# Narrow-head attentions with the first Q made in the score banks, and an expert search that counts by bf16 matmuls

**Profiler page.** How to read it: one execution, slowest core, us unless ns; L and a number is a source line. 1 busy time by engine, 2 the same in 40 slices (tenths; PEclk the granted TensorE clock), 3 DMA queues, 4 the chain that set the end, 5 groups by cost and what they waited for, 6 DMA issues and landing times. The chain is left out here.

```text
span 3111.4 us, 42687 instructions
## 1 busy us (share of the span) xinstructions
PE 2747.0 (88%) x14733; PEld 1646.2 (53%) x14780; DVE 1538.8 (49%) x3826; ACT 1143.3 (37%) x2197; POOL 1151.5 (37%) x860
## 2 busy tenths in 40 slices
PE   8999868999997799968899999629799999969997
PEld 5555432333333799932333333318655655659997
DVE  4222367878882211167688888261365555441111
ACT  1122322645555233203344455422154445323322
POOL 2000013122101333324677766323266565623332
PEclk9999987999997899978999999759799999979998
DMA  3000024333411799942423240342300000039996
GB/s 120 0 1 1 8 54 77 63 75 53 71 22 53 248 329 324 293 115 42 71 51 53 52 64 7 115 171 33 100 5 1 5 1 1 1 120 332 320 319 210
DMA packets 226226, 309.41 MB, mean 99 GB/s; under 512 B 33060, under 2 KB 176444, under 8 KB 226012
## 3 DMA queue, kind: packets, MB, share of 16 engines
q1 hardware_dynamic: 205516, 273.12, 31.0%
q0 software_dynamic: 20496, 33.57, 4.7%
HBM read 259.10 MB, written 46.66 MB: 98 GB/s over the span
## 5 line engine op out<-in xcount | busy, mean ns | idle before, releaser
L1442 DVE CUSTOM_DVE_ANT_0 PS<-PS,L2a_biasq 128x512 f32<-128x512 f32 x512 | 344.3, 716 | 71.0 <-PE PS L1241 64.3
L1365 ACT ACTIVATE L2a_ex<-PS 128x1024 f32<-128x1024 f32 x256 | 260.8, 1023 | 276.9 <-PE PS L1297 214.3
L1186 POOL TENSOR_TENSOR L2a_ex<-L2a_ex,L2a_keeps 128x1024 int32<-128x1024 int32 x128 | 300.3, 2353 | 165.8 <-ACT L2a_ex L1365 164.2
L1445 DVE TENSOR_REDUCE L1a_mx<-PS 128x1 f32<-128x512 f32 x512 | 326.0, 683 | 55.1 <-PE PS L1241 51.9
L3253 POOL TENSOR_SCALAR L3a_sm<-L3a_sm,L3a_rs 128x128 f32<-128x128 f32 (+3 forms) x256 | 273.7, 1090 | 192.4 <-DVE L3a_rs L3496 192.3
L1365 ACT ACTIVATE L1a_ex<-PS 128x1024 f32<-128x1024 f32 x256 | 254.4, 1023 | 236.9 <-PE PS L1294 236.0
L1241 PE MATMUL PS<-L2a_kst,L2a_qst 96*128 96x512 bf16 x512 | 189.2, 405 | 25.1 <-DVE L2a_mx L1442 19.3
L1241 PE MATMUL PS<-L1a_kst,L1a_qst 96*128 96x512 bf16 x512 | 185.7, 399 | 13.8 <-DMA L1a_qst<-L1a_q_parts 12.4
L1977 ACT ACTIVATE L1f_hT<-PS,L1f_b 128x128 f32<-128x128 f32 x312 | 89.0, 368 | 218.4 <-PE PS L1935 218.4
L1294 PE MATMUL PS<-L2a_qst,L2a_kst 99*128 99x512 bf16 x512 | 158.3, 391 | 4.3 <-DMA L2a_qst<-L2a_nT 4.2
L1977 ACT ACTIVATE L3f_hT<-PS,L3f_b 128x128 f32<-128x128 f32 x312 | 89.0, 368 | 191.3 <-PE PS L1935 191.3
(11 more groups left out here) (582 smaller groups left out, 4999.0 us busy)
## 6 DMA issues: line engine op xcount, KB each, us to landing
L1f_w<-in_L_ffn_w_dram SPq DMA_DIRECT2D x78, 1024.0 KB, 7.7
L3f_w<-in_L_ffn_expert_w_dram SPq DMA_DIRECT2D x78, 1024.0 KB, 8.0
L1a_kst<-L1a_k_parts SPq DMA_DIRECT2D x96, 128.0 KB, 4.5
L2a_kst<-L2a_k_parts SPq DMA_DIRECT2D x96, 128.0 KB, 4.4
L2f_w<-in_L_ffn_fc1s_dram SPq DMA_DIRECT2D x8, 1024.0 KB
L2f_w<-in_L_ffn_fc2s_dram SPq DMA_DIRECT2D x8, 1024.0 KB
L1a_k_parts<-L1a_parts SPq DMA_DIRECT2D x8, 768.0 KB, 3.5
L1a_qst<-L1a_q_parts SPq DMA_DIRECT2D x96, 64.0 KB, 5.2
```

Source lines behind the costliest of these rows:

```text
L1186: pool.tensor_tensor(e, e, keeps[:, u, None, :].broadcast_to([P, 2, S]), ALU.mult).then_inc(kept_s, 1)
L1365: act.activation(ex[:, n % NE, :], scores[w % 2], ACT.Exp, scale=scale).then_inc(s_exp, 1)
L1442: ins = dve.tensor_tensor_reduce(o, o, biasq[:, q, half * 512:(half + 1) * 512], 1.0, -3e38, ALU.add, ALU.max, mx[:, q, h, half:half + 1])
L1445: ins = dve.reduce_max(mx[:, q, h, half:half + 1], o, AX.X)
```

**Old kernel.**

| | before |
|---|---|
| time, median of 3 | 3114.84 us (3105.96 to 3115.15) |
| time of the profiled execution | 3113.09 us |
| its span | 3111.4 us |
| busy PE / DVE / ACT / POOL | 88% / 49% / 37% / 37% |
| granted TensorE clock, mean of the span | 0.926 |
| granted clock, 437 to 495 us (L1's attention opens) | 0.68 |
| granted clock, 1350 to 1418 us (L2's attention opens) | 0.65 |
| granted clock, 2012 to 2068 us (L2's expert search) | 0.50 |

**Reference program.**

```python
# L1: no mask, with biases.  L2: mask over (512, 1024), no biases.
qh, kh, vh = heads(ln(x) @ Wq), heads(ctx @ Wk), heads(ctx @ Wv)
attn = softmax(qh @ kh.T * scale)
x = x + (attn @ vh) @ Wo
# L2's experts
scores = softmax(xf @ gate_w.T)
vals, idx = top_k(scores.T, 256)
y = layernorm(xf[idx])
out = (gelu(y @ fc1 + b1) @ fc2 + b2) * vals
xf = xf.at[idx].add(out)
```

**Change tried.** In the attentions, the first batch's Q is made right after K's first half: TensorE turns the rows into two banks of the score area and makes Q in the two others; ScalarE copies both out, Q twice (once as f32, once as its high bf16 part), VectorE does the rest of the split, and SyncE stores it ahead of K's second half. Q gets a third pair of buffers in the tile of the exponentials. The second batch's K (all of it in L1, the first half in L2) is made ahead of the first search, split by GpSimd after the second batch's rows, and stored from another place in SyncE's queue: in L1 one such store stands ahead of the first maxima's rows. In the expert layer of L2 the comparison writes bf16 in two halves, the count over 16 tiles is summed by 16 matmuls with a bf16 matrix of ones, and two small operations become one.

```diff
--- before.py
+++ after.py
@@ -880,20 +880,21 @@
     UNITS = 16
     SLOTS = B * G
     NE = 8
-    USES = [n if n < 2 else 0 if masked else n % 2 for n in range(3 * B)]
+    USES = [n if n < 3 else 0 if masked else n % 2 for n in range(3 * B)]
     passed = K["passed"]
 
     def first_group(b):
         return G * (b - 1) - (1 if masked and b > 1 else 0)
 
     def has_chunk(s, n):
-        return [b for b in range(1, B) if first_group(b) == s - n]
+        return [b for b in range(2, B) if first_group(b) == s - n]
 
     first, script, visits = [], [], {}
     for m in range(DT):
-        first += [("k", 0, m, h) for h in range(2)] + [("split", m)]
-    first += [("xT", 0, f) for f in range(DT)] + [("q", 0, m) for m in range(DT)] + [("split", 2)]
-    first += [("v", 0, 0, 0), ("v", 0, 0, 1), ("stats",)] + [("max", 0, i) for i in range(NMAX)] + [("negate", 0), ("neg", 0)]
+        first += [("k", 0, m, h) for h in range(2)] + [("split", m)] + ([("queries",)] if m == 0 else [])
+    first += [("v", 0, 0, 0), ("v", 0, 0, 1), ("stats",)]
+    first += [("k", 1, m, h) for m in range(1 if masked else DT) for h in range(2)]
+    first += [("max", 0, i) for i in range(NMAX)] + [("negate", 0), ("neg", 0)]
     for f in range(NMAX * (SLOTS - 1)):
         s, i = 1 + f // NMAX, f % NMAX
         w = f // 3 if f < 33 else 11 + (f - 33) // 2
@@ -902,6 +903,11 @@
             script += [(w, 0, ("negate", s)), (w + 1, 2, ("neg", s))]
     for b in range(1, B):
         start = UNITS * first_group(b)
+        if b == 1:
+            script += [(start + 2 + h, 2, ("k", b, m, h)) for m in range(1, DT) if masked for h in range(2)]
+            script += [(start + 4 + f, 2, ("xT", b, f)) for f in range(DT)]
+            script += [(start + (13 if masked else 7) + m, 2, ("q", b, m)) for m in range(DT)]
+            continue
         script += [(start + 2 + (11 if masked else 6) * m + h, 2, ("k", b, m, h)) for m in range(DT) for h in range(2)]
         script += [(start + 4 + f, 2, ("xT", b, f)) for f in range(DT)]
         script += [(start + (24 if masked else 11) + m, 2, ("q", b, m)) for m in range(DT)]
@@ -952,12 +958,15 @@
             any_ = sb(c, pre + "any", [P, QT])
         whole = [(kf[:, 0, :], parts[:, 0, :, :]),
                  (ex[:, 2, :], ex[:, 4:6, :].rearrange("p e n -> p (e n)").bitcast(BF16)[:, 0:3 * SK].rearrange("p (i n) -> p i n", i=3)) if masked
-                 else (kf[:, 1, :], parts[:, 1, :, :])]
+                 else (kf[:, 1, :], parts[:, 1, :, :]),
+                 (ex[:, 3, :], ex[:, 6:8, :].rearrange("p e n -> p (e n)").bitcast(BF16)[:, 0:3 * SK].rearrange("p (i n) -> p i n", i=3))]
         (wk_in, wq_in, wv_in, bias_in, bout_in, mask_in, wo_in, zeroed, made, ch_s, mv_s, std_s, rstd_s, xn0_s, xn_s, bo_s, dparts_s, pparts_s,
          nr_s, nt_s, nin_s, s_full, s_exp, pv_s, o_free, mk_full, mk_s, low_s, rb_s, at_s, sums_in, inv_out) = (sem(pre + n) for n in (
             "wk_in", "wq_in", "wv_in", "bias_in", "out_bias_in", "mask_in", "wo_in", "zeroed", "constants_made", "dve_chain", "var_ready",
             "std_ready", "rstd_ready", "first_rows_ready", "rows_ready", "out_bias_added", "parts_by_dve", "parts_by_pool", "neg_ready", "neg_turned", "neg_in",
             "scores_full", "exp_done", "products_done", "products_taken", "mask_full", "mask_done", "split_by_pool", "inverse_in", "attention_ready", "sums_in", "inverse_out"))
+        xt_full, xt_taken, q_full, q_taken = (sem(pre + n) for n in (
+            "first_rows_turned", "first_rows_taken", "first_queries_full", "first_queries_taken"))
         inv_s, ones_in, kept_s = sem(pre + "inverse_ready"), sem(pre + "ones_in"), sem(pre + "masked_by_pool")
         stacked = [sem(pre + "stacked%d" % g) for g in range(G)]
...
@@ -1076,28 +1085,28 @@
                     sp.dma_start(mraw[:], t["mask_SxS2_bk0"].rearrange("(k p) n -> p k n", p=P)).then_inc(mask_in, 16)
                 store(0)
                 stack_keys(0)
-                store(1)
+                store(2)
+                stack_queries(0)
                 sp.wait_ge(zeroed, 3)
                 sp.dma_start(kst[ROWS:ROWS + 3, :, :], row1[0:3, None, :].broadcast_to([3, H, SK])).then_inc(ones_in, 16)
-                store(2)
-                stack_queries(0)
+                store(1)
                 stack_keys(1)
                 stack_queries(1)
                 if biased:
                     sp.dma_start(bo[:], t["L1_xattn_bo"].rearrange("(a n) -> a n", a=1).broadcast_to([P, D])).then_inc(bout_in, 16)
                 for dst, src in wo_loads:
                     sp.dma_start(dst, src).then_inc(wo_in, 16)
+                if not masked:
+                    store(3)
                 negated(0)
                 for s in range(2, G):
                     stack_keys(s)
                     stack_queries(s)
+                store(3 if masked else 4)
                 for s in range(SLOTS - 1 if masked else 0):
                     g = s % G
                     for b in has_chunk(s, 2):
                         store(3 * b + 2)
-                    if s == 2:
-                        stack_keys(G)
-                        stack_queries(G)
                     if g != 1 and s and s + G - 1 < SLOTS:
                         stack_keys(s + G - 1)
                         stack_queries(s + G - 1)
@@ -1107,7 +1116,9 @@
                     for n in range(2):
                         for b in has_chunk(s, n):
                             store(3 * b + n)
-                    if g == 1 and s > 1 and s + G - 1 < SLOTS:
+                        if s == n:
+                            store(4 + n)
+                    if g == 1 and s + G - 1 < SLOTS:
                         stack_keys(s + G - 1)
                         stack_queries(s + G - 1)
                     negated(s + 1)
@@ -1117,11 +1128,12 @@
                         stack_keys(s + G - 1)
                         stack_queries(s + G - 1)
                     if g == 1 and b + 1 < B:
-                        store(3 * (b + 1) + 1)
+                        if b:
+                            store(3 * (b + 1) + 1)
                         store(3 * (b + 1) + 2)
                     if s:
                         take_sums(s - 1)
-                    if g == 0 and b + 1 < B:
+                    if g == 0 and b and b + 1 < B:
                         store(3 * (b + 1))
                     if g == 1 and b + 1 < B:
                         stack_keys(s + G - 1)
@@ -1160,7 +1172,10 @@
                 pool.wait_ge(rstd_s, 2)
 
                 def rows(b, tiles=range(QT)):
-                    V.wait_full(pool, 0, at["xT", b - 1, DT - 1])
+                    if b == 1:
+                        pool.wait_ge(xt_full, DT)
+                    else:
+                        V.wait_full(pool, 0, at["xT", b - 1, DT - 1])
                     for k in tiles:
                         n = b * QT + k
                         pool.tensor_scalar(xn[:, k, :], X[:, n, :], mv[:, n, 0:1], rstd[:, n:n + 1], ALU.subtract, ALU.mult).then_inc(xn_s, 1)
@@ -1186,12 +1201,23 @@
                     pool.tensor_tensor(e, e, keeps[:, u, None, :].broadcast_to([P, 2, S]), ALU.mult).then_inc(kept_s, 1)
 
                 rows(1)
+                for chunk in range(3, 4 if masked else 5):
+                    split(pool, chunk, chain)
                 if masked:
                     pool.wait_ge(mk_s, 2 + KT)
                 for s in range(SLOTS if masked else 0):
                     for u in range(4):
                         keep(s, u, 0)
                         keep(s, u, 1)
+                        if s == 0:
+                            if u == 0:
+                                split_high(pool, 4, chain)
+                            if u == 1:
+                                split_low(pool, 4, chain)
+                            if u == 3:
+                                split_high(pool, 5, chain)
+                        if s == 1 and u == 0:
+                            split_low(pool, 5, chain)
                         for b in has_chunk(s, 0):
                             if u == 0:
...
@@ -1315,7 +1341,20 @@
                         mm.then_inc(pv_s, 1)
 
                 for j in first:
+                    if j[0] == "queries":
+                        pe.wait_ge(xn0_s, QT)
+                        for f in range(DT):
+                            for k in range(QT):
+                                mm = pe.transpose(PS[:, 4 + f, k * P:(k + 1) * P], xn[:, k, f * P:(f + 1) * P], ident[:])
+                            mm.then_inc(xt_full, 1)
+                        pe.wait_ge(wq_in, 16)
+                        pe.wait_ge(xt_taken, DT)
+                        for m in range(DT):
+                            for k in range(DT):
+                                mm = pe.matmul(PS[:, 6 + m, :], wq[:, k, m * P:(m + 1) * P], xT[:, k, :], start=(k == 0), stop=(k == DT - 1))
+                            mm.then_inc(q_full, 1)
```

(59 more changed lines are left out.)

**Outcome.** Change in run time: -1.0%.

| | before | after |
|---|---|---|
| time, median | 3114.99 us (3105.96 to 3115.41) | 3081.51 us (3073.72 to 3088.58) |
| ratio, 95% interval | | 0.9899 [0.9869, 0.9929] |
| time of the profiled execution | 3113.09 us | 3080.51 us |
| its span | 3111.4 us | 3078.8 us |

The account below looks back on a forecast made before the run. None of the three openings was taken as bound by TensorE's rate alone; the search was one serial chain. Search 18, first attention 5 and second 6 us sum to 29: 3114.84 becomes 3086 us, range 3073 to 3101.

Parts of the forecast that it names:

- the search: Threshold search of L2's expert layer: matmuls replace VectorE's count, 1.6 to 2.2 us less a step, 18 us in all.
- L1's loop: Score loop of the first attention: four K fills of 1.98 us on TensorE leave it, counted as 5 us.
- L1's opening: Start of the first attention: search some 3.5 us sooner, but a K store precedes the score rows; nothing counted.
- L2's attention: Second narrow-head attention: about 2 us from its opening and 4 from two fills moved, 6 us in all.
- the matmul: Each of sixteen bf16 matmuls in a search step: at most 0.11 us, taken from 32 transposes in 3.60 us.
- VectorE's wait behind the comparison: In a search step, matmul time beyond the comparison's second half: 1.2 us of an estimated 1.8.
- The weights of the experts: L2's experts after the search: DMA engines go quiet before its new end, so weights don't become the next wait.
- the K fills: First attention: four fills of 1.98 us on TensorE leave the score loop; 5 us, since VectorE limits part.
- The opening: Start of L2's attention, VectorE busy throughout: copies of xT and Q lost, two K copies gained; about 2 us.

**Why the prediction held, and which terms were mis-sized.**

The main cause: the threshold search of L2's experts no longer counts on VectorE. Its ten steps fell from 52.06 to 28.83 us, and with that change alone the kernel took 3094.1 us instead of 3113.14, about 19 of the some 32 us of the whole. With the attentions' part alone it took 3102.45.

- **The total.** Forecast were 3086 us, 29 less, within 3073 to 3101; measured were 3081.51, 33.5 less by the medians. That the sum came this near is in part luck: the search and L1's loop gave more than forecast, L1's opening and L2's attention less, and these errors met.
- **The search, forecast 18 us, was 23.2.** The mechanism was right: the count of 1.99 us left a serial chain, sixteen small matmuls took its place, and a step fell from 5.21 to 2.89 us. Mis-sized was the matmul: 0.11 us apiece was taken as a bound from a burst of transposes of twice the columns, where 16 took 1.21 us beside the comparison, 0.076 apiece, and 1.03 when nothing interrupted them. So VectorE's wait behind the comparison, estimated at 1.2 us, was 0.67, which in ten steps is the difference. The granted clock was 0.50 (1.2 GHz) as before, so no faster clock explains it. With the comparison in one piece 19.6 us of the gain remained: the count's leaving, with the one small operation that went (about 0.25 us a step by the trace before), is the gain, and the overlap adds 3.7.
- **The weights of the experts don't become the next wait: right, but the reason given was wrong.** The prediction had the DMA engines quiet before the search's new end. The search ended at 2037.2 us, and the engines went on, with a busy share of 1.03 and then 0.86, to about 2047. What spared the change is the work between: the tokens' lists and rows take 30.0 us from the search's end to the first matmul with those weights (29.9 before), so the weights were in some 20 us early. With the new search alone the stage of the experts was 19.1 us shorter (234.33 to 215.26). What that is short of 23.2 went to a slow start of the routing ahead of the search, 23.0 us there and 22.0 in the trace of the whole change, for 19.1 before. It lay between 18.6 and 23.0 us over eight traces, 20.8 in the other one with the old search, so no cost of the change stands out of its scatter.
- **L1's opening, forecast to win nothing: it lost 5.0 us.** The prediction saw the store of the next K ahead of the maxima's rows in SyncE's queue, but took GpSimd's split to end near 493 us, no later than the rows had gone out before. It began only at 490.15 and ended at 496.7: GpSimd had stood idle for 18.35 us up to 480.6, and then had two bias sums and the next rows to make first; the first score came 66.2 us after the stage's start instead of 61.2. With the rows put ahead of that store, in one run, it came at 56.1, and the stage was 11.3 us shorter (544.1 to 532.8). That is what the change left on the table.
- **L1's loop, forecast to win 5 us, won about 12.7** (first score to the last slot's maxima: 445.8 to 433.1 us; 433.8 to 437.3 in four other traces with this attention). Mis-sized were most likely the K fills, counted at 5 us. Four of 1.98 us left the loop, 7.9 us in all, and TensorE was busy in it for 425.5 us before and for 415.4 after, so they may have been worth their full time. The small operations of the maxima met GpSimd less often (20.4 to 16.5 us over the stage), which can be 3.9 more. These shares are counted from the traces; no run separates them.
- **L2's attention, forecast 6 us, gave 1.5** (647.3 to 645.8 us; 642.5 to 643.5 in three other traces with it, so 1.5 to some 5). The opening, forecast at about 2 us, won 3.1. The loop won almost 10 us in the third slot (8 to 9 in the three others), which the prediction did not see: VectorE had waited 14.4 us for a slot's sums, which SyncE sent behind transfers that now go out earlier. That this wait made the slot long is read from the trace; no run changes it alone. And it lost 4.0 and 3.9 us in the first two slots (2.7 to 2.9 and 2.6 in the three others), which the prediction did not see either: the operations that turn maxima into rows came to lie beside GpSimd's multiplications, and five of them took 5.15 us in the first slot instead of 0.94. With the masking that met them cut short, so that some masked keys were not zeroed, these slots took 36.8 and 33.4 us instead of 40.7 and 39.9; with as much cut at another time the first slot, where they still met, kept 40.3. The third slot lost little by either, and why it takes 35 us stays open, as does why the fourth became 2.7 us longer (38.9 to 41.7).

The Trainium skill, page "SBUF — State Buffer", section "SBUF: two separate sides", says that VectorE and GpSimd share one pair of ports as an exclusive lock, which a VectorE operation with two inputs in SBUF needs against a GpSimd operation that reads SBUF, and that the loser waits for the whole instruction. The trace agrees: the operations with two inputs took 2.36 and 2.26 us beside multiplications of 2.35, each about the length of one, while in the next slot the maximum, which has one input, took its usual 0.19 us (at 1478.39) wholly beside a multiplication.

**What to carry to other kernels.**

In a serial chain of small steps, look for the reduction that TensorE can do by accumulating: sixteen tiny matmuls cost 1.03 us here where the count on VectorE cost 1.99 and a matmul behind it. When work is moved earlier, read the in-order queues at the new place: one store whose data is late holds everything behind it, here 10 us at L1's opening; in the kernel before, 24 gathers that had stood behind such a store went out ahead of a slot's sums, which VectorE awaited for 14.4 us. And ask beside what the small operations of a critical chain will now run: a shift of some microseconds put two or three operations of 0.17 us beside GpSimd's work, which cost 3 to 4 us a slot. When a stream of weights is feared as the next wait, look also at what stands between the shortened part and their first use: here 30 us did.

**What the runs showed of the hardware.**

- Sixteen bf16 matmuls of 128 rows, 128 weight columns and 64 moving columns, weights loaded each time, took 1.03 us in a row at a granted clock of 0.50, 0.064 us each.
- A VectorE operation of 16 numbers a partition, with two inputs in SBUF, took up to 2.36 us beside a GpSimd multiplication of 2.35 us, and 0.17 us without one.
